# An early-fusion transformer block on one core: attention times v one chunk per step, position rows ahead of the scores, FFN matmuls between the last transposes

## The chip, the core and the metric

One core of a Trainium2 chip runs the whole block as one program. The metric is the device time of the program in microseconds (us), lower is better. A profile of one execution lies beside it, with its own time.

## What is computed

Two images (3 x 128 x 128) are cut into 256 patches each and become 256 rows of 192 features after rounding to 8-bit steps; 32 text rows follow each, so 288 rows per image. Then an attention layer and a feed-forward layer (FFN), both with a layer norm ahead and a residual:

```python
h = concat([tok(x), txt], axis=1)                  # 2 x 288 x 192
q, k, v = norm(h) @ Wq / 8, norm(h) @ Wk, norm(h) @ Wv     # 8 heads, 64, 64 and 96 wide
content = (q + rel_content_bias) @ k.T
pos     = relative_shift((q + rel_pos_bias) @ pos_k.T)     # pos_k = central_mask_embed @ Wpos
attn    = softmax(content + pos)
h = h + concat_heads(attn @ v) @ Wout + bout
h = h + gelu(norm(h) @ in_weight.T + in_bias) @ out_weight
```

## The kernel before

**Items.** All TensorE work is a list of items, made by `plan_items` (lines 50 to 146). Item number i writes PSUM bank i % 8, and each item names the engine that evicts it: "A" (ScalarE) or "V" (VectorE); where none is given, `add` (line 57) alternates them. TensorE walks the list strictly in order (lines 797 to 1018). Ahead of item i it waits until item i-8 is evicted. ScalarE and VectorE walk the same list and take their own evictions in order. So the list sets the order of all three engines.

**Attention tiles.** `attention_tiles` gives 18 tiles per image in the order of (t, head): for four heads of the first 128 queries (t=0), the same four heads of the next 128 queries (t=1), then one tile (2, group) that holds the 32 text queries of those four heads; then all that for heads 4 to 7. Tile g runs from 0 to 35. Its items are:
- "s", g: the scores, q times k (L920, or L929 for the text tile, in tiles of 32 columns). VectorE adds them to the position terms in `att` and finds the maximum (L705). ScalarE then takes the exponential (L520), without an item of its own, at the place of s in its walk. VectorE takes the reciprocal of the sums (L643), some tiles later. GpSimd multiplies by it (L497, L500).
- "x", g: the transposes of the weights (L936, two of 128 x 128, and L938 for a text tile), evicted into `attT`; "xt": the transposes of four tiles' text columns (L942), evicted into `attX`.
- "o", nth, c: weights times v of four heads for an image (nth = 0 to 3), one of three chunks c of 128 output columns. One item is 16 instructions (L969) in tiles of 32 columns. At c = 0 the text keys' part for all three chunks (L962, 24 instructions) runs first, so it also waits for the two banks that come next. An o item waits for every x and xt of its four heads.

s runs LAG = 4 steps ahead of x. In step g the plan adds the scores (four tiles at a time), then the items of `filler`, then x of tile g-4, an xt where four tiles are complete, and then, O_FIRST = 4 steps after a text tile's x, the three items of o.

**Position terms.** "aT", n (L895) transposes row tile n's position products, evicted with a mask (L560 on ScalarE, L694 on VectorE); n = 1, 2 belong to the first image, 3 and 4 to the second, 0 to the text rows of both. "T", b, c (L907, bf16) multiplies 16 of these rows with a mask of distances, and is evicted into `tpos` (L393). From there one DMA a band on SP's queue (L443) brings the rows of an image chunk to `att`, where the scores of the tile need them; the text rows of the first image go over GpSimd's queue (L401). T(0, c) come in bursts of six with two q or k items (L857) ahead of each. T(1, c) waits for aT 3 or 4. The first image's scores s 0 to 3 follow T(0, 17).

**The end.** "y", n (L980, L986) is the output projection of row tile n; VectorE evicts it, takes the moments and normalises (L620) after GpSimd's root (L475). "x2T", n (L849) transposes the normalised rows, evicted by ScalarE. "f1", group, m (L996) is one of six column blocks of the FFN's first matmul: group 0 is the first image's 256 rows and needs x2T 1 and 2, group 1 the rest. "f2", n (L1006, L1014) is the second matmul. `early` puts y 1, y 2, x2T 1 and x2T 2 into the attention steps; `tail` is a list written out by hand.

Before, the order around the places that the change touches is this:

```
... q(0,3) k(0,3) T x6 | s0 s1 s2 s3 aT3 aT4 q(1,0) k(1,0) | T(1,0) T(1,4) T(1,1) T(1,5) T(1,2) T(1,6) T(1,3) ...
... x9 k(1,3) x10 x11 x12 xt o(0,0) o(0,1) o(0,2) s17 x13 s18 s19 s20 s21 x14 x15 ...
... s22 to s25 x18 x19 x20 x21 xt o(1,0) o(1,1) o(1,2) s26 ...
... x27 y2 x28 x29 x30 xt o(2,0) o(2,1) o(2,2) s35 x31 x32 x33 x2T1 x34 xt x2T2 x35 f1(0,0) f1(0,1)
    o(3,0) o(3,1) o(3,2) f1(0,2) f1(0,3) y0 y3 y4 f1(0,4) f1(0,5) f2(1) x2T3 x2T4 x2T0 f2(2) f1(1,0) ...
```

Of the kernel before, what the change touches and what calls it, by code (L numbers as in the profile page):

```python
# [15 lines left out]
EPS = 1e-5  # L16


O_FIRST = 4


def chunk_strips(c):


    place = [(c, 0), (c, 32), (c, 64)]
    place.insert(3 - c, (3, 32 * c))
    return place
BURST = 6
# [3 lines left out]
def attention_tiles(H):  # L32


    tiles = []
    for g in range(H // 4):
        tiles += [(t, h) for t in range(2) for h in range(4 * g, 4 * g + 4)]
        tiles.append((2, g))
    return tiles


def band_order(CHUNKS):


    half = (CHUNKS - 2) // 2
    image = [t * half + c + 4 * up for t in range(2) for c in range(half // 2) for up in range(2)]
    return image + list(range(CHUNKS - 2, CHUNKS))


def plan_items(B, H, PAIRS, CHUNKS, HID, VH, LAG):  # L50

    items = []
    turn = [0]

    def add(kind, *key, eng=None):
        if eng is None:
            eng = "AV"[turn[0] % 2]
            turn[0] += 1  # L60
        items.append((kind, key, eng))

    tiles = attention_tiles(H)
    per = len(tiles)

    add("peak", eng="V")
    add("posg", eng="A")
    for n in (1, 2):
        add("tok", n, eng="V")
    add("xnT", 0, eng="A")  # L70
    add("vt", 0, eng="A")
    add("xnT", 1, eng="A")
    add("vt", 1, eng="A")
    add("v", 1, 0, eng="A")
    for n in (3, 4):
        add("tok", n, eng="V")
    add("xnT", 2, eng="A")
    add("wa", eng="A")
    add("v", 2, 0, eng="A")
    for n in (1, 2):  # L80
        add("v", n, VH - 1, eng="V")
    add("ta", eng="V")
    for n in (3, 4):
        add("xnT", n, eng="A")
    add("q", 0, 0, eng="A")
    for n in (3, 4):
        add("v", n, VH - 1, eng="V")
        add("aT", n - 3, eng="A")
    add("q", 0, 1, eng="A")
    add("aT", 2, eng="V")  # L90
    fill = [("k", 0, 0), ("k", 0, 1)]
    fill += [(kind, 0, p) for p in range(2, PAIRS) for kind in "qk"]
    order = band_order(CHUNKS)
    for n, c in enumerate(order):
        if n % BURST == 0:
            for it in fill[0:2]:
                add(*it)
            fill = fill[2:]
        add("T", 0, c)

    def bands(a, z):
        return [("T", 1, c) for c in order[a:z]]

    filler = {0: [("aT", 3), ("aT", 4), ("q", 1, 0), ("k", 1, 0)], 1: bands(0, 4),
              2: bands(4, 8) + [("q", 1, 1)], 3: [("k", 1, 1)] + bands(8, 10), 4: bands(10, 14), 5: bands(14, 18),
              6: [("v", 3, 0)], 7: [("v", 4, 0)], 8: [("q", 1, 2)], 10: [("k", 1, 2)], 12: [("q", 1, 3)],
              14: [("k", 1, 3)]}

    G = B * per

    early = {per + LAG + 8: ("y", 1), per + LAG + 9: ("y", 2), G + LAG - 3: ("x2T", 1), G + LAG - 2: ("x2T", 2)}
    engines = {"y": "V", "x2T": "A", "f1": "A", "f2": "V"}
    ready = []
    for g in range(G + LAG):
        if g < G and tiles[g % per][0] == 2:
            add("s", g, eng="V")
        elif g < G and tiles[g % per][1] % 4 == 0:
            for q in range(4):
                add("s", g + q, eng="V")
        for it in filler.get(g, []):  # L120
            add(*it)
        if g >= LAG:
            b, n = divmod(g - LAG, per)
            t, h = tiles[n]
            add("x", g - LAG)
            if t < 2 and h % 4 == 3:
                add("xt", b, h // 4, t)
            if ready and ready[0][0] <= g:
                nth = ready.pop(0)[1]
                for c in range(3):  # L130
                    add("o", nth, c)
            if t == 2:
                ready.append((g + O_FIRST, b * H // 4 + h))
        if g in early:
            add(*early[g], eng=engines[early[g][0]])

    f1 = [("f1", 0, m) for m in range(HID)]
    tail = []
    for _, nth in ready:
        tail += [f1.pop(0), f1.pop(0)] + [("o", nth, c) for c in range(3)] + [f1.pop(0), f1.pop(0)]  # L140
    tail += [("y", 0), ("y", 3), ("y", 4)] + f1
    tail += [("f2", 1), ("x2T", 3), ("x2T", 4), ("x2T", 0), ("f2", 2)]
    tail += [("f1", 1, m) for m in range(HID)] + [("f2", 3), ("f2", 0), ("f2", 4)]
    for it in tail:
        add(*it, eng=engines.get(it[0]))
    return items


def early_fusion_kernel(nc, xpat, txt, wpat, tok_b, wq, wqT, wk, wv, wout, bout, wpos, cols, w1, w2,
# [5 lines left out]
    N = NP + NT  # L155
# [5 lines left out]
    H = HDK // DK  # L161
    HDV = wv.shape[2]
    DV = HDV // H
    HID = w1.shape[2] // 128
# [15 lines left out]
    LAG = 4  # L180
# [5 lines left out]
    G = B * PER  # L186
    assert NP == 2 * TP and NT == 32 and U * H == 128 and STRIP * H == 32 and SPLIT * NB <= NS and H % 4 == 0 and B == 2

    items = plan_items(B, H, PAIRS, CHUNKS, HID, VH, LAG)
    index = {(kind, *key): i for i, (kind, key, _) in enumerate(items)}  # L190

    with ExitStack() as ctx:
        def sb(name, shape, dt=F32):
            return ctx.enter_context(nc.sbuf_tensor(name, shape, dt))

        def sem(name):
            return ctx.enter_context(nc.semaphore(name))

        psum = ctx.enter_context(nc.psum_tensor("psum", [128, 8, 512], F32))

        early = sb("early", [128, max(KT * BP + KT * D, HID * NP)])
# [26 lines left out]
        h = sb("h", [TP, NTILES, D])  # L228
# [18 lines left out]
        aT = sb("aT", [KA, B, CHUNKS, 128], BF16)  # L247
# [25 lines left out]
        emptied = {"A": sem("emptied_by_act"), "V": sem("emptied_by_dve")}  # L273
# [32 lines left out]
        emptied_upto = []  # L306
        count = {"A": 0, "V": 0}
        for _, _, e in items:
            count[e] += 1
            emptied_upto.append(count[e])  # L310
# [100 lines left out]


        ROOT_AT = sum(kind == "s" for kind, _, _ in items[:index["y", 2]]) - 2
        NORM_AT = index["y", 2] + 4
        while items[NORM_AT][2] != "V":
# [374 lines left out]
        def _(pe):  # L790
# [6 lines left out]
            for i, (kind, key, eng) in enumerate(items):  # L797
# [39 lines left out]
                elif kind == "tok":  # L837
                    n = key[0]
                    b = (n - 1) // 2
# [4 lines left out]
                elif kind in ("xnT", "x2T"):  # L844
                    n = key[0]
# [5 lines left out]
                elif kind in ("q", "k"):  # L851
                    b, p = key
# [6 lines left out]
                elif kind == "v":  # L859
                    n, half = key  # L860
# [14 lines left out]
                elif kind == "vt":  # L875

                    b = key[0]
# [8 lines left out]
                elif kind == "aT":  # L886
                    n = key[0]
# [9 lines left out]
                elif kind == "T":  # L897

                    b, c = key
# [9 lines left out]
                elif kind == "s":  # L909

                    b, n = divmod(key[0], PER)
# [19 lines left out]
                elif kind == "x":  # L931
                    g = key[0]
# [6 lines left out]
                elif kind == "xt":  # L939
                    b, grp, t = key  # L940
                    pe.wait_ge(weights_done, weights_upto(b * PER + tiles.index((t, 4 * grp + 3))))
                    last = nc.tensor.transpose(bank[:, 0:TP], textw[:, (b * H // 4 + grp) * 2 + t, :], idf[:])  # L942
                elif kind == "o":


                    nth, c = key
                    b, a = divmod(nth, H // 4)
# [7 lines left out]

                    if c == 0:

                        for ahead in (1, 2):
                            pe.wait_ge(emptied[items[i + ahead - 8][2]], emptied_upto[i + ahead - 8])
                        for cc in range(3):  # L960
                            for q, (hh, d0) in enumerate(chunk_strips(cc)):
                                nc.tensor.matmul(psum[q * 32:(q + 1) * 32, (i + cc) % 8, 0:N],  # L962
                                                 v[hh * NT:(hh + 1) * NT, b * JT + 2, a * DV + d0:a * DV + d0 + 32],
                                                 attX[hh * NT:(hh + 1) * NT, nth % 2, :], start=True, stop=False)
                    for j in range(2):
# [5 lines left out]
                elif kind == "y":  # L971
                    n = key[0]
# [4 lines left out]
                    for c in range(OC if n else OC // 2):  # L977
                        if n:
                            b, c0 = (n - 1) // 2, (n - 1) % 2 * TP
                            last = nc.tensor.matmul(bank[:, 0:D], oT[b][:, c, c0:c0 + TP], wo_s[:, c, :],  # L980
                                                    start=(c == 0), stop=(c == OC - 1))
                        else:

                            for q in range(2 * B):
                                half, b = divmod(q, B)
# [4 lines left out]
                elif kind == "f1":  # L990
                    group, m = key
# [6 lines left out]
                elif kind == "f2":  # L998
                    n = key[0]
# [8 lines left out]
                    else:  # L1008

                        for m in range(HID // 2):  # L1010
                            wait_emptied(pe, "f1", group, HID // 2 + m)
                            for q in range(2 * B):
                                half, b = divmod(q, B)
# [77 lines left out]
```

## Time and profile before

| | us |
|---|---|
| median of 3 runs (134.97 to 135.24) | 135.2 |
| the profiled execution | 134.94 |
| its span, first to last instruction | 133.1 |
| TensorE busy (matmuls) | 123.9 (93%) |
| VectorE busy | 66.8 (50%) |
| ScalarE busy | 63.8 (48%) |
| GpSimd busy | 39.5 (30%) |

In the profile PE is TensorE, PEld its weight loads, DVE VectorE, ACT ScalarE, POOL GpSimd and SP SyncE. A row of the timeline has the start in us, the length in us, the engine, the line of the kernel, the operation, out<-in, the tile and shape, and how many instructions were merged; the bracket at its end is the engine's idle time before the row and the instruction that is taken to have ended it. Matmuls overlap, so a row's length is more than the time until the next one may start: the difference between the starts of two rows is what counts. The inferred releaser is the last one by the profile; where that had long been done, it was another.

### The profile page before, as it was taken

What the parts mean: (1) busy time and instruction counts of PE and PEld (TensorE: products, weight loads), DVE (VectorE), ACT (ScalarE), POOL (GpSimd) and SP (SyncE); (2) the same over time, 40 slices, a digit from 0 to 9 for tenths busy, and PEclk for the clock granted to TensorE, in tenths of its full rate; (3) what the DMA queues carried; (4) which work ended last, traced back from release to release, by engine and by line L of the source; (5) the groups of instructions that cost most, each with busy time, mean ns of one, the idle gap of its engine ahead of it and who ended that gap; (6) DMA issues with size and microseconds to landing.
All of it is one profiled execution on the core that took longest, in us unless ns stands there. A gap on an engine that the chain in (4) does not pass through costs nothing.

```text
span 133.1 us, 3418 instructions
## 1 busy us (share of the span) xinstructions
PE 123.9 (93%) x1183; PEld 79.8 (60%) x1183; DVE 66.8 (50%) x263; ACT 63.8 (48%) x204; POOL 39.5 (30%) x99
## 2 busy tenths in 40 slices
PE   6999999999998897999799889999969999999992
PEld 2354765466665653666455545776455679886881
DVE  2699319656459476486718634666530233510041
ACT  2112322784559867366916963954277210314400
POOL 6313073000029426063806841837050000300000
DMA  3999991000786968841000000000000000010011
GB/s 103 243 279 232 360 272 39 0 5 0 205 231 185 202 170 228 226 119 49 0 0 7 0 0 5 2 0 0 5 0 0 5 0 0 0 34 30 0 32 44
DMA packets 8192, 11.03 MB, mean 83 GB/s; under 512 B 1408, under 2 KB 6752, under 8 KB 8176
## 3 DMA queue, kind: packets, MB, share of 16 engines
q1 hardware_dynamic: 7552, 10.11, 28.0%
q10 hardware_dynamic: 336, 0.34, 1.2%
q0 software_dynamic: 288, 0.36, 1.1%
q8 instruction: 10, 0.16, 0.5%
q14 instruction: 6, 0.05, 0.1%
HBM read 5.06 MB, written 0.44 MB: 41 GB/s over the span
## 4 chain that ended last, share of the span: by engine, by line
PE 82%; DVE 5%; ACT 5%; POOL 3%; issue 3%; ACTq 0%
PE psum L857 10%; PE psum L969 9%; PE psum L996 9%; PE psum L871 9%; PE psum L794 7%; PE psum L1006 6%; PE psum L980 6%; PE psum L936 5%; PE psum L920 5%; PE psum L907 3%; DVE att L705 3%; ACT att L520 3%; PE psum L962 2%; POOL att L500 2%; PE psum L849 2%
## 5 line engine op out<-in xcount | busy, mean ns | idle before, releaser
L520 ACT ACTIVATE att<-att,nmax 128x288 f32<-128x288 f32 x36 | 18.9, 525 | 8.9 <-DVE nmax L705 8.9
L705 DVE CUSTOM_DVE_ANT_0 att<-psum,att 128x288 f32<-128x288 f32 x36 | 15.7, 446 | 5.2 <-PE psum L929 3.3
L497 POOL TENSOR_SCALAR textw<-att,rsum 128x32 f32<-128x32 f32 x32 | 9.3, 290 | 27.6 <-DVE rsum L643 27.6
L500 POOL TENSOR_SCALAR att<-att,rsum 128x256 f32<-128x256 f32 (+1 forms) x36 | 17.2, 480 | 1.0 <-DVE rsum L643 1.0
L936 PE MATMUL psum<-idf,att 128*128 128x128 f32 x72 | 13.5, 285 | 2.2 <-ACT attT L354 1.0
L936 PEld LDWEIGHTS psum<-idf,att 128*128 128x128 f32 x72 | 8.0, 141 | 9.5 <-issue 4.8
L996 PE MATMUL psum<-xnT,w_s 96*128 96x256 f32 (+1 forms) x48 | 12.5, 409 | 0.2 <-ACT xnT L529 0.2
L871 PE MATMUL psum<-wv_s,xnT 96*128 96x384 f32 (+2 forms) x32 | 12.6, 524 | 0.0
L969 PE MATMUL psum<-attT,v 128*32 128x288 f32 x192 | 12.5, 408 | 0.0
L475 POOL TENSOR_TENSOR rstd<-vareps,neghalf 128x1 f32<-128x1 f32 (+2 forms) x6 | 4.4, 726 | 26.3 <-DVE vareps L614 26.3
L794 PE MATMUL psum<-warm 128*128 128x512 bf16 x29 | 9.8, 478 | 1.2 <-DVE act_dummy L587 1.2
L996 PEld LDWEIGHTS psum<-xnT,w_s 96*128 96x128 f32 x48 | 8.9, 190 | 3.2 <-DVE attX L370 0.5
L920 PE MATMUL psum<-kc,qc 64*128 64x288 f32 x64 | 10.3, 430 | 0.0
L857 PE MATMUL psum<-xnT,wq_s 96*128 96x288 f32 x32 | 9.7, 425 | 0.0
L969 PEld LDWEIGHTS psum<-attT,v 128*32 128x32 f32 x192 | 6.0, 109 | 6.2 <-issue 2.0
L857 PE MATMUL psum<-xnT,wk_s 96*128 96x288 f32 x32 | 9.0, 409 | 0.0
L401 POOL DMA_DIRECT2D att<-tpos x8 | 4.0, 513 | 16.1 <-ACT tpos L393 16.1
L980 PE MATMUL psum<-wo_s,oT 128*128 128x192 f32 x48 | 8.5, 330 | 0.0
L715 DVE COPY oT<-psum 128x288 f32<-128x288 f32 x5 | 2.3, 457 | 12.2 <-PE psum L969 12.2
L907 PE MATMUL psum<-mask,aT 128*32 128x288 bf16 x144 | 6.2, 289 | 2.1 <-ACT aT L560 1.2
L980 PEld LDWEIGHTS psum<-wo_s,oT 128*128 128x128 f32 x48 | 7.7, 190 | 0.5 <-issue 0.5
L572 ACT COPY oT<-psum 128x288 f32<-128x288 f32 x7 | 2.8, 398 | 10.9 <-PE psum L969 10.9
(112 smaller groups left out, 198.8 us busy)
## 6 DMA issues: line engine op xcount, KB each, us to landing
att<-tpos SPq DMA_DIRECT2D x32, 144.0 KB, 2.7
w_s<-in_w SPq DMA_DIRECT2D x2, 576.0 KB, 12.8
wv_s<-in_wv SPq DMA_DIRECT2D x1, 576.0 KB, 7.7
wo_s<-in_wout SPq DMA_DIRECT2D x1, 576.0 KB, 10.8
attT<-in_bucket_mask SPq DMA_DIRECT2D x1, 447.5 KB, 10.7
wqT_s<-in_wqT SPq DMA_DIRECT2D x1, 386.0 KB, 8.5
wq_s<-in_wq SPq DMA_DIRECT2D x1, 384.0 KB, 9.5
wk_s<-in_wk SPq DMA_DIRECT2D x1, 384.0 KB, 10.0
```

The lines of the kernel that those rows point to most:

```text
L500: nc.gpsimd.tensor_scalar(e, e, rsum[:, g:g + 1], 1.0, ALU.mult, ALU.mult).then_inc(weights_done, 1)
L520: nc.scalar.activation(e, e, ACT.Exp, bias=nmax[:, g:g + 1], scale=-1.0, accum_out=esum[:, g:g + 1]).then_inc(exp_done, 1)
L705: last = nc.vector.tensor_tensor_reduce(e, bank[:, 0:N], e, -1.0, BIG, ALU.add, ALU.min, nmax[:, g:g + 1])
L794: nc.tensor.matmul(bank, warm[:, 0:128], warm[:], start=True, stop=True)
L857: last = nc.tensor.matmul(bank[:, 0:N], w_s[:, k, p * 128:(p + 1) * 128], xnT[:, k, b * N:b * N + N], start=(k == 0), stop=(k == KT - 1))
L871: last = nc.tensor.matmul(bank[:, 0:width], xnT1[0:rows, k, first_query(n):first_query(n) + TP], wv_s[0:rows, k, half * VW:half * VW + width],
L907: last = nc.tensor.matmul(bank[32 * q:32 * q + 32, 0:N], aT[:, b, c, 32 * q:32 * q + 32], mask[:, first:first + N], start=True, stop=True)
L920: last = nc.tensor.matmul(bank[:, 0:N], qc[half, hh // 2, c0:c0 + TP], kc[half, hh // 2, keys], start=True, stop=True)
L936: last = nc.tensor.transpose(bank[:, j * TP:(j + 1) * TP], e[:, j * TP:(j + 1) * TP], idf[:])
L969: last = nc.tensor.matmul(bank[q * 32:(q + 1) * 32, 0:N], v[:, b * JT + j, d0:d0 + 32], attT[:, (b * H + hh) % RING, j, :], start=False, s ...
L980: last = nc.tensor.matmul(bank[:, 0:D], oT[b][:, c, c0:c0 + TP], wo_s[:, c, :], start=(c == 0), stop=(c == OC - 1))
L996: last = nc.tensor.matmul(bank[:, 0:width], w1_s[:, k, m * 128:(m + 1) * 128], xnT[:, k, c0:c0 + width], start=(k == 0), stop=(k == KT - 1))
```

## The change

- The o items of a group come one per step: chunk c of a text tile's group is due 2 + c steps after its x, in place of all three at 4 steps. The banks of the three chunks are no longer neighbours, so the text keys' part at chunk 0 looks up the three banks and waits for their last users.
- aT 3 and aT 4 are moved from behind s3 into the second and third burst of T(0, c), each behind the q and k items.
- x2T 1 and x2T 2 come three steps earlier, and group 0's f1 0 to 3 follow in the last four steps, between the x items; f1 4 comes ahead of o(3, c), f1 5 behind y4.
- Items behind an inserted one take the other evicting engine where they alternate.

The order after:

```
... q(0,2) k(0,2) aT3 T x6 | q(0,3) k(0,3) aT4 T x6 | s0 s1 s2 s3 q(1,0) k(1,0) | T(1,0) ...
... x9 k(1,3) x10 o(0,0) x11 o(0,1) x12 xt o(0,2) s17 x13 ...
... s22 to s25 x18 x19 o(1,0) x20 o(1,1) x21 xt o(1,2) s26 ...
... x27 y2 x28 o(2,0) x29 o(2,1) x30 xt o(2,2) x2T1 s35 x31 x2T2 x32 f1(0,0) x33 f1(0,1) x34 xt f1(0,2) x35
    f1(0,3) f1(0,4) o(3,0) o(3,1) o(3,2) y0 y3 y4 f1(0,5) f2(1) x2T3 x2T4 x2T0 f2(2) f1(1,0) ...
```

```diff
@@ -16,7 +16,7 @@
 EPS = 1e-5
 
 
-O_FIRST = 4
+O_FIRST, O_STEP = 2, 1
 
 
 def chunk_strips(c):
@@ -96,19 +96,24 @@
             for it in fill[0:2]:
                 add(*it)
             fill = fill[2:]
+            if n:
+                add("aT", 2 + n // BURST)
         add("T", 0, c)
 
     def bands(a, z):
         return [("T", 1, c) for c in order[a:z]]
 
-    filler = {0: [("aT", 3), ("aT", 4), ("q", 1, 0), ("k", 1, 0)], 1: bands(0, 4),
+    filler = {0: [("q", 1, 0), ("k", 1, 0)], 1: bands(0, 4),
               2: bands(4, 8) + [("q", 1, 1)], 3: [("k", 1, 1)] + bands(8, 10), 4: bands(10, 14), 5: bands(14, 18),
               6: [("v", 3, 0)], 7: [("v", 4, 0)], 8: [("q", 1, 2)], 10: [("k", 1, 2)], 12: [("q", 1, 3)],
               14: [("k", 1, 3)]}
 
     G = B * per
 
-    early = {per + LAG + 8: ("y", 1), per + LAG + 9: ("y", 2), G + LAG - 3: ("x2T", 1), G + LAG - 2: ("x2T", 2)}
+    f1 = [("f1", 0, m) for m in range(HID)]
+    early = {per + LAG + 8: [("y", 1)], per + LAG + 9: [("y", 2)], G - 2: [("x2T", 1)], G - 1: [("x2T", 2)]}
+    for g in range(G, G + LAG):
+        early[g] = [f1.pop(0)]
     engines = {"y": "V", "x2T": "A", "f1": "A", "f2": "V"}
     ready = []
     for g in range(G + LAG):
@@ -126,18 +131,13 @@
             if t < 2 and h % 4 == 3:
                 add("xt", b, h // 4, t)
             if ready and ready[0][0] <= g:
-                nth = ready.pop(0)[1]
-                for c in range(3):
-                    add("o", nth, c)
+                add("o", *ready.pop(0)[1:])
             if t == 2:
-                ready.append((g + O_FIRST, b * H // 4 + h))
-        if g in early:
-            add(*early[g], eng=engines[early[g][0]])
-
-    f1 = [("f1", 0, m) for m in range(HID)]
-    tail = []
-    for _, nth in ready:
-        tail += [f1.pop(0), f1.pop(0)] + [("o", nth, c) for c in range(3)] + [f1.pop(0), f1.pop(0)]
+                ready += [(g + O_FIRST + O_STEP * c, b * H // 4 + h, c) for c in range(3)]
+        for it in early.get(g, []):
+            add(*it, eng=engines[it[0]])
+
+    tail = [f1.pop(0)] + [("o", nth, c) for _, nth, c in ready]
     tail += [("y", 0), ("y", 3), ("y", 4)] + f1
     tail += [("f2", 1), ("x2T", 3), ("x2T", 4), ("x2T", 0), ("f2", 2)]
     tail += [("f1", 1, m) for m in range(HID)] + [("f2", 3), ("f2", 0), ("f2", 4)]
@@ -955,11 +955,12 @@
 
                     if c == 0:
 
-                        for ahead in (1, 2):
-                            pe.wait_ge(emptied[items[i + ahead - 8][2]], emptied_upto[i + ahead - 8])
+                        banks = [index["o", nth, cc] for cc in range(3)]
+                        for later in banks[1:]:
+                            pe.wait_ge(emptied[items[later - 8][2]], emptied_upto[later - 8])
                         for cc in range(3):
                             for q, (hh, d0) in enumerate(chunk_strips(cc)):
-                                nc.tensor.matmul(psum[q * 32:(q + 1) * 32, (i + cc) % 8, 0:N],
+                                nc.tensor.matmul(psum[q * 32:(q + 1) * 32, banks[cc] % 8, 0:N],
                                                  v[hh * NT:(hh + 1) * NT, b * JT + 2, a * DV + d0:a * DV + d0 + 32],
                                                  attX[hh * NT:(hh + 1) * NT, nth % 2, :], start=True, stop=False)
                     for j in range(2):
```

## Rows read from the trace of the kernel before

**Rows 1.** The page, its busy times: us (share of the span) and instructions of each engine.

```profile
PE 123.9 (93%) x1183; PEld 79.8 (60%) x1183; DVE 66.8 (50%) x263; ACT 63.8 (48%) x204; POOL 39.5 (30%) x99
```

**Rows 2.** The timeline of TensorE, 37 to 44 us.

```profile
37.46 0.92 PE L907 MATMUL psum<-mask,aT 128*32 128x288 bf16 x24
...
39.48 1.08 PE L895 MATMUL psum<-idb,a 128*32 128x128 bf16 x64
...
43.89 1.30 PE L907 MATMUL psum<-mask,aT 128*32 128x288 bf16 x32 [1.20 <-ACT aT L560]
```

**Rows 3.** The timeline of VectorE, 37 to 43 us.

```profile
37.94 1.19 DVE L393 COPY tpos<-psum 128x288 f32<-128x288 f32 x3
39.62 0.46 DVE L705 CUSTOM_DVE_ANT_0 att<-psum,att 128x288 f32<-128x288 f32 x1 [0.49 <-PE psum L920]
...
41.38 1.22 DVE L694 TENSOR_TENSOR aT<-psum,own 128x1024 bf16<-128x1024 bf16 x1
```

**Rows 4.** The timeline of ScalarE, 42 to 44 us.

```profile
42.21 1.53 ACT L560 ACTIVATE aT<-psum,own 128x256 bf16<-128x256 bf16 x4
43.64 0.47 ACT L534 ACTIVATE qc<-psum,colv 128x256 f32<-128x256 f32 x1
```

**Rows 5.** The bands' DMAs of line 443, issued from 30 to 39 us.

```profile
DMA to landing us min/median/max: 2.5/2.7/4.2
```

**Rows 6.** The timeline of TensorE, 66 to 71 us.

```profile
66.09 0.75 PE L962 MATMUL psum<-attX,v 32*32 32x288 f32 x24 [0.56 <-DVE attX L370]
66.77 3.12 PE L969 MATMUL psum<-attT,v 128*32 128x288 f32 x48
69.70 0.67 PE L929 MATMUL psum<-kc,qz 128*32 128x288 f32 x8
70.30 0.44 PE L936 MATMUL psum<-idf,att 128*128 128x128 f32 x2
70.67 1.24 PE L920 MATMUL psum<-kc,qc 64*128 64x288 f32 x8
```

**Rows 7.** The timeline of ScalarE, 65 to 67 us.

```profile
65.48 0.92 ACT L354 COPY attT<-psum 128x256 f32<-128x256 f32 x3
```

**Rows 8.** The timeline of TensorE, at o1's start.

```profile
77.64 0.75 PE L962 MATMUL psum<-attX,v 32*32 32x288 f32 x24 [0.51 <-DVE attT L354]
```

**Rows 9.** The timeline of VectorE, the eviction of s25.

```profile
76.31 0.44 DVE L705 CUSTOM_DVE_ANT_0 att<-psum,att 128x288 f32<-128x288 f32 x1
```

**Rows 10.** The timeline of TensorE, 90 to 116 us.

```profile
90.67 0.82 PE L936 MATMUL psum<-idf,att 128*128 128x128 f32 x6
91.33 0.27 PE L942 MATMUL psum<-idf,textw 128*128 128x128 f32 x1
...
95.13 0.67 PE L929 MATMUL psum<-kc,qz 128*32 128x288 f32 x8
...
97.39 0.41 PE L936 MATMUL psum<-idf,att 128*128 128x128 f32 x2 [1.00 <-ACT attT L354]
...
105.01 1.99 PE L996 MATMUL psum<-xnT,w_s 96*128 96x256 f32 x8
106.93 1.18 PE L986 MATMUL psum<-wo_s,oT 128*32 128x192 f32 x24
...
112.05 1.89 PE L996 MATMUL psum<-xnT,w_s 96*128 96x256 f32 x8
113.78 2.12 PE L1006 MATMUL psum<-w_s,early 128*128 128x192 f32 x12
115.89 0.93 PE L849 MATMUL psum<-idf,xn 128*96 128x128 f32 x6
```

**Rows 11.** The timeline of ScalarE, behind the last exponential.

```profile
96.90 0.35 ACT L354 COPY attT<-psum 128x256 f32<-128x256 f32 x1
```

**Rows 12.** The timeline of VectorE, 105 to 116 us.

```profile
105.14 0.46 DVE L715 COPY oT<-psum 128x288 f32<-128x288 f32 x1 [1.48 <-PE psum L969]
...
115.36 0.96 DVE L620 TENSOR_SCALAR xn<-h,meanvar,rstd 128x192 f32<-128x192 f32 x3 [1.29 <-POOL rstd L475]
```

## Prediction

> **What bounds the kernel now.** I read the page's busy times first, then the time-ordered instructions of TensorE, and for each of its gaps those of the engine named there. TensorE is busy 123.9 of 133.1 us [rows 1], so 9.2 us are idle, both ends of the span included. The idle stretches that the change touches are few: 1.20 us ahead of the second image's position rows [rows 2], 0.56 and 0.51 us ahead of two of the four attention-times-v bursts [rows 6, 8], and 1.00 us ahead of x33, one of the last weights' transposes [rows 10]. TensorE takes its items strictly in order, so with equal work the time changes only by what happens to such stretches, by new ones, and by what one kind of matmul costs when it follows another. The change adds and drops no matmul. I replay TensorE's order from one fixed point to the next.
>
> **Part 1, the transposes aT3 and aT4 moved ahead of s0 to s3.** They are 1.0 us of TensorE between the scores and q(1,0) (1.08 less what overlaps, [rows 2]); T(1,0) then waits 1.20 us for ScalarE's eviction of aT3, which had queued behind four exponentials [rows 4]. That wait goes. What is late next? T(1,3), the seventh of the eight T items, reuses the bank of q(1,0), whose eviction follows the same four exponentials on ScalarE. These follow VectorE's evictions of s0 to s3, which begin at 39.62 [rows 3]. After the change VectorE has, ahead of s0, the eviction of aT4 (1.22 us) and behind it three T bands (1.19 us). aT4 ends on TensorE at about 37.46 + 1.0 = 38.5 (the T block that began at 37.46 is now after it), VectorE starts on it at 38.6, ends at 39.85, has the bands done at 41.0, and s0 begins 1.4 late. ScalarE no longer has aT3 (43.64 - 42.21 = 1.43 us) between the exponentials and q(1,0). So q(1,0)'s eviction starts at 42.21 + 1.4 = 43.6 instead of 43.64. T(1,3) and all behind it gain 0.05 to 0.1 us: **-0.1**. The 1.20 us of idle time is not won, it is moved, partly to s1 (which now waits for aT4's bank) and mostly to T(1,3). The engines' alternation also flips for a few items (q(0,3) to VectorE, k(0,3) to ScalarE), before 38 us where VectorE has room. The DMA queues: SP's band of chunk 7 leaves some 0.4 us later, as its eviction now stands behind aT3's on ScalarE; with a landing of 2.7 to 4.2 us [rows 5] it is there by 40 to 41.1, and s0 isn't taken before 41.0. POOL's text bands start about 0.7 us later and are needed many us later. Bounds: the full 1.20 won (nothing late next), or 0.4 lost (a band that lands late, 4.2 instead of 2.7, cuts into s0).
>
> **Part 2, o0 split.** Before, x11, x12 and a text transpose lie ahead of o0, whose 3.61 us ([rows 6], 66.09 to 69.70) run in one go. After, the order is x10, o(0,0), x11, o(0,1), x12, text transpose, o(0,2), s17. The text matmuls of all three banks still run at the first chunk, so it waits for three banks; the third belonged to x9, which ScalarE evicts at 65.48 to 65.85 (the first of three copies [rows 7]), behind the exponentials of s13 to s16. Nothing moved can make that earlier, so o0 starts at about 66.0 instead of 66.09, now with 0.22 + 0.22 + 0.11 = 0.55 us of transposes still to do (0.22 a tile: 90.67 to 91.33 for three [rows 10]).
> Then the breaks. The o matmuls use tiles 32 columns wide, four at a time, the x transposes the full 128. [Rows 6] price a change of width: o0's image part is twelve groups of four in 2.93 us (66.77 to 69.70), 0.244 a group, so the eight instructions of s17 should take 0.49, but the transposes behind them start after 0.60; those two transposes then take 0.37 to the next tiled item against 0.22 among their like. That is 0.11 + 0.15 = **0.26 us for going full and back**. Each of o0, o1, o2 gets two more such breaks: 0.52. Part 2 is 0.55 + 0.52 - 0.09 = **+1.0**. All that follows hangs on s17 (VectorE's eviction, reciprocal, GpSimd, x15 and so on), so it is carried on.
> The Trainium skill's page "TensorEngine Tiling (Array Packing)", section Key Properties, has it that changing the tiling mode, not just the tile, drains TensorE. By that rule splitting a burst costs a drain each way, and the trace agrees (0.11 us on leaving). Without the rule and the breaks the sum would be 1.8 lower, which is rival B.
>
> **Part 3, o1.** Before it starts at 77.64 [rows 8] behind x20, x21 and a text transpose. After it stands behind x19 and needs the bank of s25, which VectorE evicts at 76.31 to 76.75 [rows 9]. It starts at 76.9, 0.76 earlier, with 0.55 of transposes and 0.52 of breaks still ahead of s26: **+0.3**.
>
> **Part 4, o2 to the FFN.** y2 ends at 90.67 as before, apart from the shift so far. (VectorE normalises for x2T1 behind the fourth item after y2, now o(2,1): done by about 95.2, and x2T1 comes at 95.7, so it isn't held.) Between there and s35 come two breaks for o2 (0.52), and the transposes x2T1 (0.22), which also stand between tiled items (0.26): s35 starts 1.0 late, at 96.1 instead of 95.13 [rows 10]. Behind s35 the first FFN matmuls f1(0,0) now stand ahead of x33, whose wait was the 1.00. But f1 waits for the eviction of x2T2, and ScalarE takes that after the exponential of tile 35, which waits for s35. Before, ScalarE was done with that exponential and began its next eviction at 96.90, for 0.35 [rows 11]; TensorE went on at 97.39, 0.14 behind its end. After, that is 97.9, and f1(0,0) starts at 97.9 + 0.35 + 0.14 = 98.4: the filler has a wait of its own of 1.0 us. From there: five f1 tiles, of 0.87 (two in 1.73 [rows 10]) and 0.1 more, an estimate, for the first behind a wait, 4.45; x33, x34, x35 and a text transpose, 0.88; entry to tiled 0.1. o3 starts at 103.8 and, with o0's 3.6 and the way back to full width, is followed at 107.5.
> Next y0. Before, two f1 tiles lay between o3 and y0 and hid the eviction of o3's last chunk; now y0 follows at once and waits for VectorE: 0.13 until the eviction begins (105.01 to 105.14), 0.46 for it [rows 12] and 0.14 back. y0 starts at 108.2 instead of 106.93, and y4 ends at 113.3 instead of 112.05.
> Next x2T3. Its chain (y4, moments, GpSimd's root, normalising) ends on VectorE's first piece at 115.36 + 0.35 [rows 12], so TensorE may start at 115.84, 3.79 after y4's end. Before, two f1 tiles and f2(1) filled that to 0.05 us (115.89). After, one f1 tile has gone ahead of y0 and TensorE idles some 0.9. So x2T3 starts at 113.3 + 3.8 = 117.1: **+1.2** for this part, its s35 shift in it. Behind it nothing moves.
>
> **Sum.** -0.1 + 1.0 + 0.3 + 1.2 = +2.4 us. The profiled execution took 134.94 us with a span of 133.1, 0.26 below the median of 135.2; its rows are replayed, so the span goes to 135.5 and that execution to 137.3. Against the median it is 137.6. I take **137.5**.
>
> **Rivals.**
> A, faster: VectorE, ScalarE and GpSimd set the pace from o0 to the FFN, and TensorE's gaps there are their lag behind the bursts of 3.6 us. The gaps named above, part 1's left out, are 2.07 us together; of the rest of the 9.2 I put one more here. If spreading lets the others keep up, these 3.1 go and the breaks (1.8) come on top: -1.3, with the tail +0.2 and part 1 (-0.1), -1.2 in all, 134.0. It decides from where less than 1.3 us of gaps is left between o0 and the FFN. For it: for most of a burst the others have nothing new to evict. Against it: every gap but two hangs on a score's eviction, and no score moves ahead of an o chunk that stood before it.
> B: the breaks cost nothing, as the matmuls' ends are modelled. Seven breaks less: +0.6, 135.8. Against: starts, not ends, were used.
> C: part 1 wins its whole stall, as s0's eviction gets past the T bands: +1.3, 136.5.
> D: each chunk has its own list of waits. The gaps of 0.56 and 0.51 ahead of o0 and o1 stand where the named releasers do not matter to o, while o2 (TensorE ahead of its waits) has none. If such a list shows at the later chunks of o0 to o2 too, up to six times 0.5, half of that gives +3.9, 139.0.
> E: nothing gets measurably different, since FFN tiles do cover the exponential's wait and breaks are half as dear; that needs two terms wrong at once.
>
> **How the numbers follow.** Forecast (136.8 to 138.2) 0.55; A 0.07; B 0.11; C 0.12; D 0.11; E 0.04. The range that leaves out A, E and half of D is 135.7 to 138.8. 0.2% (0.27 us) is about what a measurement of this kernel can tell from no change. Faster than that: A, 0.07, and a little of E, 0.08; within it 0.05; slower 0.87.
>
> **What would show it.** T(1,0) without a wait and T(1,3) starting within 0.2 us of its old time (43.89 and six T items of 1.30/8, so 44.9); s0's eviction at about 41.0; o0's text matmuls at 66.0 less the shift so far, and s17 1.0 later than before; the pair of transposes between two chunks taking 0.47 to 0.5 from one tiled start to the next; s35 some 2.2 later than before in all; a gap of about 1 us before the first f1, one of 0.7 before y0 and one of 0.9 before the last three x2T. It would be wrong if ScalarE reaches q(1,0) well before 43.5, if x transposes between o chunks show no extra time, or if f1(0,0) starts at once behind x32.

## The result and the profile after

The changed kernel takes 138.0 us (137.88 to 138.38), the kernel before 135.19: ratio 1.022 (1.019 to 1.024), 2.8 us slower. The forecast was 137.5 us (136.8 to 138.2), that is +2.4. The profiled execution took 138.38 us with a span of 136.6. With most of these kernels the granted TensorE clock falls for a stretch in some executions, which take some per cent longer; the ratios leave these out, and where the only profile is of such an execution (aT_only, before_maxwaits, ffn_cover) I read rows outside that stretch.

Busy times of the changed kernel's page, as [rows 1]:

```profile
PE 125.7 (92%) x1183; PEld 79.3 (58%) x1183; DVE 67.8 (50%) x265; ACT 63.3 (46%) x202; POOL 39.8 (29%) x99
```

The work is the same, 1183 matmul instructions; TensorE is idle 10.9 us in place of 9.2 and "busy" 1.8 longer. By my reading the latter holds the tile-width breaks, seven of some 0.3 us: overlapping matmuls that follow each other more slowly still count as busy.

The time until the first band T(0,0) differs from profile to profile (31.48 in that of before, 31.95 here), though the items ahead of it are the same. So I measure all places from that row on. Timelines of TensorE, before and then after, first and last rows of that count:

```profile
31.48 0.93 PE L907 MATMUL psum<-mask,aT 128*32 128x288 bf16 x24
...
128.42 2.22 PE L1006 MATMUL psum<-w_s,qc 128*128 128x192 f32 x12
```

```profile
31.95 0.92 PE L907 MATMUL psum<-mask,aT 128*32 128x288 bf16 x24
...
131.88 2.22 PE L1007 MATMUL psum<-w_s,qc 128*128 128x192 f32 x12
```

That is 96.94 before and 99.93 after: **+2.99 us** on the path, against +2.8 between the medians.

**Part 1.** After, TensorE, VectorE and ScalarE around the position rows ([rows 2 to 4] are their like):

```profile
43.67 0.92 PE L907 MATMUL psum<-mask,aT 128*32 128x288 bf16 x24
44.88 0.43 PE L907 MATMUL psum<-mask,aT 128*32 128x288 bf16 x8 [0.29 <-ACT qz L538]
```

```profile
39.09 1.23 DVE L694 TENSOR_TENSOR aT<-psum,own 128x1024 bf16<-128x1024 bf16 x1 [0.67 <-PE psum L895]
40.23 1.18 DVE L393 COPY tpos<-psum 128x288 f32<-128x288 f32 x3
41.33 0.45 DVE L705 CUSTOM_DVE_ANT_0 att<-psum,att 128x288 f32<-128x288 f32 x1
```

```profile
43.91 0.46 ACT L534 ACTIVATE qc<-psum,colv 128x256 f32<-128x256 f32 x1
```

T(1,0) starts without a wait and T(1,3) waits for q(1,0), as forecast. s0 is evicted 1.24 us later by the common count (41.33 - 31.95 against 39.62 - 31.48), behind aT4 and three bands without a pause (forecast 1.4), and so ScalarE reaches q(1,0) 0.20 earlier (43.91 - 31.95 against 43.64 - 31.48; forecast 0.04). s4, behind the bands and q(1,1), starts 0.28 earlier (47.81 - 31.95 against 47.62 - 31.48; forecast 0.1).

**Parts 2 and 3.** TensorE after, from x10 to s17 and at o1 ([rows 6, 8]):

```profile
64.21 0.38 PE L936 MATMUL psum<-idf,att 128*128 128x128 f32 x2
66.24 0.75 PE L963 MATMUL psum<-attX,v 32*32 32x288 f32 x24 [1.65 <-ACT attT L354]
66.92 1.18 PE L970 MATMUL psum<-attT,v 128*32 128x288 f32 x16
68.03 0.44 PE L936 MATMUL psum<-idf,att 128*128 128x128 f32 x2
68.40 1.18 PE L970 MATMUL psum<-attT,v 128*32 128x288 f32 x16
...
70.97 0.67 PE L929 MATMUL psum<-kc,qz 128*32 128x288 f32 x8
...
78.31 0.75 PE L963 MATMUL psum<-attX,v 32*32 32x288 f32 x24 [1.12 <-DVE nmax L705]
...
83.04 0.67 PE L929 MATMUL psum<-kc,qz 128*32 128x288 f32 x8
```

o0 waits for an attT eviction of ScalarE, o1 for a score's eviction, 1.65 and 1.12 us. From one chunk to the next, with a pair of transposes between, it is 68.40 - 66.92 = 1.48; the chunk alone was 2.93/3 = 0.98 and the pair 0.22. A break is 0.28 here, 0.26 in the forecast.

**Part 4.** TensorE after, s35 to the last x2T ([rows 10]):

```profile
97.97 0.69 PE L929 MATMUL psum<-kc,qz 128*32 128x288 f32 x8
...
100.26 1.10 PE L997 MATMUL psum<-xnT,w_s 96*128 96x256 f32 x4 [0.79 <-ACT xnT L529]
...
105.92 0.75 PE L963 MATMUL psum<-attX,v 32*32 32x288 f32 x24 [0.22 <-issue]
106.59 3.12 PE L970 MATMUL psum<-attT,v 128*32 128x288 f32 x48
110.39 1.18 PE L987 MATMUL psum<-wo_s,oT 128*32 128x192 f32 x24 [0.67 <-DVE oT L715]
...
115.50 1.03 PE L997 MATMUL psum<-xnT,w_s 96*128 96x256 f32 x4
...
119.34 0.93 PE L849 MATMUL psum<-idf,xn 128*96 128x128 f32 x6 [0.86 <-DVE xn L620]
```

The three gaps forecast are there, ahead of the first f1, of y0 and of x2T3: 0.79, 0.67 and 0.86 (forecast 1.0, 0.7 and 0.9). So is one of 0.22 ahead of o3 that I had not counted.

### The profile page after: what moved, and what is told of

Its sections match the earlier page's. It is cut to its first block, busy times and chain, and to the rows that moved or that the text cites. A ratio compares the mean times of both kernels' runs of the same rounds, so it can differ in the third digit from the quotient of the medians.

```text
span 136.6 us, 3418 instructions
## 1 busy us (share of the span) xinstructions
PE 125.7 (92%) x1183; PEld 79.3 (58%) x1183; DVE 67.8 (50%) x265; ACT 63.3 (46%) x202; POOL 39.8 (29%) x99
## 4 chain that ended last, share of the span: by engine, by line
PE 60%; issue 14%; ACT 8%; DMA 6%; DVE 6%; POOL 3%; POOLq 1%; DVEq 0%; ACTq 0%
PE psum L871 9%; PE psum L857 9%; PE psum L970 7%; ACT att L520 7%; PE psum L997 5%; PE psum L1007 5%; PE psum L936 4%; PE psum L920 3%; PE psum L981 3%; DMA early<-in_xpat 3%; PE psum L794 3%; DMA att<-tpos 3%; DVE att L705 2%; PE psum L849 2%; PE psum L929 2%
## 5 line engine op out<-in xcount | busy, mean ns | idle before, releaser
L936 PE MATMUL psum<-idf,att 128*128 128x128 f32 x72 | 14.2, 287 | 0.4 <-POOL att L500 0.4
L970 PE MATMUL psum<-attT,v 128*32 128x288 f32 x192 | 13.7, 411 | 0.0
L920 PE MATMUL psum<-kc,qc 64*128 64x288 f32 x64 | 11.0, 431 | 0.0
L354 ACT COPY attT<-psum 128x256 f32<-128x256 f32 x19 | 6.7, 367 | 9.0 <-PE psum L936 8.9
L715 DVE COPY oT<-psum 128x288 f32<-128x288 f32 x8 | 3.7, 458 | 14.3 <-PE psum L970 14.3
L970 PEld LDWEIGHTS psum<-attT,v 128*32 128x32 f32 x192 | 5.2, 109 | 6.0 <-issue 2.9
L871 PEld LDWEIGHTS psum<-wv_s,xnT 96*128 96x128 f32 (+1 forms) x32 | 5.7, 190 | 3.7 <-issue 2.2
```

The source lines that it names most:

```text
L871: last = nc.tensor.matmul(bank[:, 0:width], xnT1[0:rows, k, first_query(n):first_query(n) + TP], wv_s[0:rows, k, half * VW:half * VW + width],
L920: last = nc.tensor.matmul(bank[:, 0:N], qc[half, hh // 2, c0:c0 + TP], kc[half, hh // 2, keys], start=True, stop=True)
L936: last = nc.tensor.transpose(bank[:, j * TP:(j + 1) * TP], e[:, j * TP:(j + 1) * TP], idf[:])
L970: last = nc.tensor.matmul(bank[q * 32:(q + 1) * 32, 0:N], v[:, b * JT + j, d0:d0 + 32], attT[:, (b * H + hh) % RING, j, :], start=False, s ...
```

## The experiments

Each is compared with the kernel before, run with it on the same chip. "On the path" is the count from T(0,0) to the last f2 in one profile, 96.94 before.

| run | ratio (95%) | on the path |
|---|---|---|
| the change | 1.022 (1.019 to 1.024) | +2.99 |
| o_only | 1.014 (1.011 to 1.018) | +1.88 |
| aT_only | 0.998 (0.996 to 1.001) | -0.14 |
| ffn_only | 1.008 (1.005 to 1.011) | +1.17 |
| o_whole_gated | 1.022 (1.017 to 1.027) | +2.70 |
| o_whole | 1.000 (0.999 to 1.002) | +0.04 |
| after_maxwaits | 1.018 (1.013 to 1.022) | +2.59 |
| before_maxwaits | 0.996 (0.994 to 0.997) | -0.72, from s4 on |
| aT3_only | 0.997 (0.995 to 1.000) | -0.06 |
| aT3_third | 0.996 (0.993 to 0.999) | -0.34 |
| ffn_cover | one time only | +0.51, from x28 to the last x2T |
| o_whole_max | 0.984 (0.980 to 0.989) | -1.84 |
| both | 0.982 (0.977 to 0.988) | -2.06 |

**One part at a time.** o_only has the attention-times-v hunks of the diff alone, aT_only the two aT hunks, ffn_only the x2T and f1 hunks.

> The kernel before with the attention-times-v split alone (one chunk per step, from two steps after the text tile); position rows, x2T and f1 as before. Theory (late banks plus changes of tile width): o0 starts at its old time with 0.55 us of transposes still to do and two breaks of 0.26 more (+1.0), o1 waits for s25's eviction (+0.3 by the prediction; the changed kernel's trace has +0.5), o2 has two more breaks (+0.5): 1.8 to 2.1 us slower than before, 137.0 to 137.3. Rival (breaks cost nothing, only the late banks count): 0.3 to 0.5 slower. Rival (spreading lets the other engines keep up): faster than before by up to 1 us.

> The kernel before with aT3 and aT4 alone moved ahead of the scores. Theory (the wait is only moved from T(1,0) to T(1,3), behind the exponentials, as VectorE takes s0 after aT4 and three bands): 0.1 to 0.3 us faster, 134.9 to 135.1, s0's eviction 1.4 us later than before. Rival (the stall of 1.20 is won): 1.1 to 1.2 us faster, 134.0.

> The kernel before with x2T1, x2T2 and the f1 items alone moved as in the change. Theory: x2T1 between tiled items puts s35 0.5 us later, f1(0,0) waits for ScalarE behind the last exponential in place of x33's wait, y0 waits 0.7 and x2T3 0.9 us: 0.9 us slower, 136.1. Rival (the moved matmuls fill the wait of 1.00 and nothing else waits): 1.0 us faster, 134.2.

The three add up: 1.88 - 0.14 + 1.17 = 2.91 of 2.99. o_only has the same gaps ahead of o0 and o1 as the changed kernel; its TensorE timeline:

```profile
66.41 0.75 PE L960 MATMUL psum<-attX,v 32*32 32x288 f32 x24 [1.66 <-ACT attT L351]
...
78.35 0.75 PE L960 MATMUL psum<-attX,v 32*32 32x288 f32 x24 [1.12 <-DVE nmax L702]
```

aT_only (135.02 us) can't be told from no change by its times; a stall of 1.20 won (134.0) is ruled out. ffn_only fell 0.2 beyond what was expected, with the changed kernel's four gaps (0.79, 0.22, 0.67, 0.86). Splitting o is two thirds of the loss, the FFN part the rest.

**o_whole_gated: breaks against late banks.** The changed kernel with each group's chunks together again, where the first chunk was, holding it back by the same evictions:

```diff
-O_FIRST, O_STEP = 2, 1
+O_FIRST, O_STEP = 2, 0
-            if ready and ready[0][0] <= g:
+            while ready and ready[0][0] <= g:
...
+                        if nth < 3:
+                            wait_emptied(pe, *(("x", 9), ("s", 25), ("x", 27))[nth])
```

> The changed kernel, but each group's three chunks in one go at the place of the first, with the same releasers as in the changed kernel (x9, s25 and x27 evicted) waited for by name. The start of o0 and o1 is as in the changed kernel; only the number of times that TensorE goes from full-width to 32-column tiles falls, by one each for o0 and o1 and by two for o2 with x2T1. Theory (0.26 us a break): 1.0 us faster than the changed kernel, so 1.8 slower than before, 137.0. Rival (a break costs nothing, the order and the banks do it all): as the changed kernel, 2.8 slower than before, 138.0.

By its median (138.18 us) this is the rival's result: no gain. But its four times lie between 137.5 and 139.1 us, two of them 0.5 below the changed kernel's median, so the ratio can't tell half a us. Its TensorE timeline tells more:

```profile
32.64 0.92 PE L907 MATMUL psum<-mask,aT 128*32 128x288 bf16 x24
...
67.09 0.75 PE L965 MATMUL psum<-attX,v 32*32 32x288 f32 x24 [1.86 <-ACT attT L354]
...
71.51 0.69 PE L929 MATMUL psum<-kc,qz 128*32 128x288 f32 x8
...
79.09 0.75 PE L965 MATMUL psum<-attX,v 32*32 32x288 f32 x24 [1.34 <-DVE nmax L705]
...
83.51 0.69 PE L929 MATMUL psum<-kc,qz 128*32 128x288 f32 x8
...
98.02 0.39 PE L849 MATMUL psum<-idf,xn 128*96 128x128 f32 x2 [0.26 <-DVE xn L620]
```

From o0's start to s17 it takes 4.42 us, 4.73 in the changed kernel; from o1's to s26 4.42 and 4.73 too. So a break less is worth 0.31 each time. But the gaps ahead grew by 0.21 and 0.22, as my added wait stands ahead of two others in the list, and x2T1 now waited 0.26 for its rows. On the path 0.29 remained of the 1.04 expected. The breaks do cost something, but the run does not price all of them, because the edit itself brought waits. It prices a wait, too: behind x9's eviction the changed kernel has none left in o0's list and this one two, so one that is already met takes about 0.105 us, an estimate from the 0.21.

**o_whole: the late banks.** The same without the three added lines.

> The changed kernel with each group's three chunks in one go at the place of the first and no wait for x9 or s25 (their three banks are neighbours again, freed earlier). Against the run with the same order that waited for x9, s25 and x27 by name. Theory (the late banks hold o0 and o1 back): o0 starts 1.2 us and o1 0.9 us earlier relative to it, so 2.1 us faster than it, about 0.6 us slower than before, 135.8. Rival (the engines behind TensorE set the pace, so an earlier o only makes the next gap longer): 137 to 138.

```profile
31.84 0.92 PE L907 MATMUL psum<-mask,aT 128*32 128x288 bf16 x24
...
64.35 0.74 PE L963 MATMUL psum<-attX,v 32*32 32x288 f32 x24
...
75.64 0.75 PE L963 MATMUL psum<-attX,v 32*32 32x288 f32 x24 [0.65 <-issue]
```

o0 starts 32.5 us behind T(0,0) instead of 34.45, without a gap, and o1 43.8 instead of 46.45. The run is 2.66 us shorter on the path than the gated one and level with the kernel before (135.2 us), though it still has the FFN part's loss. What costs is waiting at the first chunk for the third chunk's bank, which spreading pushed three items on, to one whose eviction isn't done. The rival (an early o only lengthens the next gap) is out: the whole 2.6 arrived at the end.

**The lists of waits.** Ahead of each o item the kernel waits for nine x, two xt, two v, one vt and the banks, each by itself. Evictions of one engine come in order, so the highest count of each engine says the same:

```diff
-                            wait_emptied(pe, "x", b * PER + n)
-                        wait_emptied(pe, "xt", b, a, t)
...
+                    for e in "AV":
+                        upto = [emptied_upto[n] for n in need if items[n][2] == e]
+                        if upto:
+                            pe.wait_ge(emptied[e], max(upto))
```

> The kernel before, but an o item waits once for each evicting engine, for the highest count it needs, in place of up to 17 waits in a row; what is waited for is the same. Theory (TensorE's queue works off its waits one by one, and where it isn't ahead that shows): the gap of 0.51 ahead of o1 goes, that of 0.56 ahead of o0 shrinks by 0.1 to 0.4 as x9's eviction is due at about the same time: 0.6 us faster, 134.6. Rival (the gaps are evictions that are late): no difference.

134.46 us, 0.996: expected 134.6. Its TensorE timeline at o0 and o1, where [rows 6, 8] have 0.56 and 0.51:

```profile
68.70 0.75 PE L964 MATMUL psum<-attX,v 32*32 32x288 f32 x24 [0.43 <-DVE attX L370]
...
79.47 0.27 PE L942 MATMUL psum<-idf,textw 128*128 128x128 f32 x1
79.67 0.74 PE L964 MATMUL psum<-attX,v 32*32 32x288 f32 x24
```

The gap ahead of o1 is gone: nothing was late there, TensorE's queue was only reading its list. That of o0 lost 0.13; the rest is x9's eviction. From s4 to the last f2 it takes 80.08 us (50.36 to 130.44), 80.80 before (47.62 to 128.42): the 0.6 of these two gaps and little else.

> The changed kernel with one wait per evicting engine ahead of each o item in place of up to 17. Theory (o0 and o1 wait for the evictions of x9 and s25, behind which one wait is left of the list; only the gap of 0.22 ahead of o3 is the list): 0.2 to 0.4 us faster than the changed kernel, 2.5 slower than before, 137.7. Rival (the lists of the separated chunks are what the change pays): 1 us or more faster than the changed kernel, 137.0 or less.

137.66 us. The path is 0.40 shorter than the changed kernel's, 0.09 of it by o0 and 0.38 by o3:

```profile
32.28 0.93 PE L907 MATMUL psum<-mask,aT 128*32 128x288 bf16 x24
...
66.48 0.75 PE L964 MATMUL psum<-attX,v 32*32 32x288 f32 x24 [1.61 <-DVE kc L676]
...
78.56 0.75 PE L964 MATMUL psum<-attX,v 32*32 32x288 f32 x24 [1.12 <-DVE nmax L705]
...
105.87 0.74 PE L964 MATMUL psum<-attX,v 32*32 32x288 f32 x24
```

The gap of 0.22 ahead of o3 is gone, those ahead of o0 and o1 stay. So lists at the separated chunks (my rival D) are not what the change pays. With short lists in both it costs 3.2 us (137.66 against 134.46, on two chips), not 2.8, as the lists cost the kernel before 0.6 and the change 0.4.

**ffn_cover: the cover of y0 and x2T3.** ffn_only with f1 2 ahead of o3, f1 3 behind it, f1 4 and 5 behind y4.

> The kernel with the FFN part alone of the change, but f1 2 only ahead of o3, f1 3 between o3 and y0, and f1 4 and 5 behind y4. Theory (the loss of that part is the cover taken from y0 and x2T3): the gaps of 0.67 and 0.86 us ahead of these go, one of about 0.5 comes ahead of o3: 1.3 us faster than the part alone, so 0.2 faster than before, 135.0 (134.8 to 135.3). Rival (the loss is the later s35 and the wait of the first f1): as the part alone, 1.1 slower than before, 136.3.

Only one of its times counts, 135.47 us, so no ratio is given. The stretch from x28 to the last x2T took 25.73 us (95.03 to 120.76; 25.22 before, 26.30 in ffn_only). The gaps ahead of y0 and x2T3 went, as expected; 0.6 came back in place of 1.3, as this one appeared ahead of o3. TensorE and ScalarE:

```profile
104.82 0.27 PE L938 MATMUL psum<-idf,att 128*32 128x128 f32 x1
107.01 0.75 PE L962 MATMUL psum<-attX,v 32*32 32x288 f32 x24 [1.05 <-ACT early L576]
```

```profile
105.13 0.37 ACT L358 COPY attT<-psum 128x256 f32<-128x256 f32 x1
105.40 0.73 ACT L361 COPY attX<-psum 32x32 f32<-32x32 f32 x4
```

The activation named has no bearing on o3. x35's transposes end at 105.09, ScalarE evicts them at once, until 106.13, and o3 starts 0.88 us behind that. In ffn_only and in the changed kernel it is 0.88 and 0.89 us (103.00 to 103.88, 105.03 to 105.92). x35 is the last of the nine x in o3's list and seven waits follow: seven of 0.105 and the 0.14 from an eviction's end to the matmul (97.25 to 97.39 in [rows 10, 11]) are 0.88, an estimate. So from x35's last transpose to o3 some 1.9 us pass, and the f1 items between them must fill that: two leave 0.22 open, one leaves 1.05. Neither theory had this term.

**aT3_only and aT3_third: what holds s0.** aT3 alone is moved, into the second burst of bands or the third, and aT4 stays behind s3.

```diff
+            if n == BURST:                 # aT3_third: n == 2 * BURST
+                add("aT", 3, eng="A")
...
```

> The kernel before with aT3 alone moved ahead of the scores; aT4 stays behind s3 and is evicted by VectorE after the scores, as before. Theory (what kept T(1,3) late in the change was aT4's eviction and the bands ahead of s0 on VectorE): s0 is evicted at most 0.4 us later than before, q(1,0) about 1 us earlier, and s4 then waits for the bands' DMAs: 0.6 us faster than before (0.4 to 1.1), 134.6. Rival (T(1,3) was held by something else): 0 to 0.3 faster, as with both moved.

> The kernel before with aT3 alone moved, into the third burst, so that its eviction on ScalarE comes behind the bands of chunks 3 and 7 and not ahead of them. Theory (with aT3 in the second burst the band of chunk 7 left late and s0 and s4 waited for the bands' DMAs, which ate the gain): s0 is evicted at its old time, T(1,3) starts 0.9 us earlier and s4 too: 0.8 us faster than before, 134.3. Rival (the bands' DMAs, one each 0.64 us on SP's queue, set s4's time whatever comes before): 0 to 0.2 faster.

Both gained less than expected, 0.6 and 0.8: by the medians 0.4 and 0.5 (134.72 against 135.09, 134.69 against 135.16), on the path 0.06 and 0.34. The profile of aT3_only is of the longest of the times that count, 135.28 us, so the path may show too little of its gain. VectorE at s0, first with aT3 in the second burst, then in the third:

```profile
40.96 0.46 DVE L707 CUSTOM_DVE_ANT_0 att<-psum,att 128x288 f32<-128x288 f32 x1 [0.93 <-DMA att<-tpos]
```

```profile
40.56 0.46 DVE L707 CUSTOM_DVE_ANT_0 att<-psum,att 128x288 f32<-128x288 f32 x1 [0.78 <-DMA att<-tpos]
```

With aT4's eviction out of the way, s0 waits for the last band's DMA, 0.9 and 0.7 us past its old place (31.90 and 31.69 are their T(0,0)). In the third burst the band of chunk 7 is evicted at its old time, yet the bands issued then took longer to land:

```profile
DMA to landing us min/median/max: 3.4/3.6/3.8
```

against 2.6 to 2.7 for those before it. So in part 1 two things stand close behind each other: VectorE's order and the bands. Why the landings lengthen stays open: from 34 to 41 us the trace of aT3_third has no DMA but these bands and 0.03 MB of instruction fetches.

**A version that beats both.** o_whole_max is before_maxwaits with `O_FIRST = 2` for 4, one number; both adds aT3_third.

> The kernel before with O_FIRST = 2 in place of 4 (the three chunks stay together, two steps earlier) and one wait per evicting engine ahead of them; position rows, x2T and f1 as before. Theory (neighbouring banks are free early, no tile-width breaks inside, TensorE not held by a list of waits): o0 starts some 1.9 us and o1 2 us earlier than before with three transposes behind them; 1.3 us faster than before, 133.8. Rival (the pace is set elsewhere, an early o moves the gaps): 0.3 faster or less.

> The two edits together: o in one go two steps earlier with one wait per engine, and aT3 in the third burst. Theory: the gains add up, as they lie behind each other on TensorE's path: 2.1 us faster than before, 133.1. Rival for the second part: 1.3 faster, 133.8.

133.35 us (0.984) and **132.84 us (0.982)**, 2.3 us below the kernel before and 5.2 below the change. The second edit added 0.2 us on the path and 0.5 by the medians, but the intervals overlap. o_whole_max's TensorE at o1:

```profile
74.22 0.66 PE L936 MATMUL psum<-idf,att 128*128 128x128 f32 x4
74.80 0.74 PE L964 MATMUL psum<-attX,v 32*32 32x288 f32 x24
```

The list alone was o_whole's gap of 0.65 ahead of o1. Of the 1.8 us, the short lists are 0.6 (before_maxwaits) and, by difference, the earlier o the rest.

## Why the prediction held, point by point

By the common count, shift against the kernel before at four places:

| step | forecast | measured |
|---|---|---|
| part 1, to s4 | -0.1 | -0.28 |
| part 2, to s17 | +1.0 | +1.08 |
| part 3, to s26 | +0.3 | +0.51 |
| part 4, to x2T3 | +1.2 | +1.67 |
| sum | +2.4 | +2.98 |

- **Part 1** was right in its mechanism: the stall moves to T(1,3) behind VectorE's later s0. Its size was a little off: 0.28 won, as s0 came 1.24 late and not 1.4, slightly more than the 0.2 within which the prediction wanted T(1,3) to stay. aT_only has the same 0.28 at s4 and keeps 0.14 of it at the end. That the bands would be no limit was only just true: aT3_only shows them 0.9 us behind the old place.
- **Part 2** was right, and o_whole shows its cause, the third bank. The break's price, 0.26, measured 0.28 and 0.31. The Trainium skill's page "TensorEngine Tiling (Array Packing)", section Key Properties, states that a change of tiling mode drains TensorE; the trace agrees in sign, with the 0.11 us more on the way out of the narrow tiles [rows 6].
- **Part 3** was mis-sized by 0.2: o1 came 0.60 earlier relative to s17, not 0.76, and its two breaks took 0.56.
- **Part 4** was right in each of its three gaps. Mis-sized was the step from the first f1 to o3, "o3 starts at 103.8": 5.66 us, not 5.4. The 0.22 of idle time in it is the list of waits behind x35's eviction. I had priced such lists only in rival D, for o0 to o2, and taken TensorE to be ahead of them elsewhere. The other 0.2 us that part 4 came out too low are small misses: s35 0.09 later than forecast, o3 to y0 0.07, y4 to x2T3 0.04.
- **Rivals.** A (others set the pace) is refuted by o_whole: an earlier o carried through in full. B (breaks free) is out by the two 0.31. C is out by aT_only. D has the right mechanism, the lists, in the wrong places: they cost the kernel before 0.6 us, and the change 0.4, of it 0.3 at o3 and 0.1 at o0. E (no measurable change) is out by the result.
- **Luck.** The steps add up to +2.4 where the path shows +2.98, a quarter more. All four have the right sign, but the end came out closer than the steps, as part 1 won 0.2 more than forecast and so took back some of what parts 3 and 4 lost, and the medians lie 2.8 and not 3.0 us apart.

## What to carry to other kernels

Before an item is spread over a fixed-order queue, look up who evicts the last buffer it needs in the new place, and where that engine's queue is then: moving the same block whole and shortening its wait lists won 1.8 us (0.6 of it by the lists alone), splitting it lost 1.9. A matmul moved into a gap fills it only if its own input isn't behind the same event, and it leaves uncovered what it covered where it stood. Where several waits are on one counter that only rises, wait once for the highest.

## What was not expected of the hardware

TensorE's queue takes visible time to work off waits that are already met, about 0.105 us each by the estimate above. Lists of up to 17 showed as 0.51 us ahead of o1 in the kernel before, put down by the profile to an eviction that had nothing to do with it, and as 0.65 "issue" in o_whole; with one wait per engine there is no gap at that place. The bands' DMAs, all of one size, took 2.6 to 2.7 us to land or 3.4 to 3.8 within 3 us of each other, enough to set when the first score is evicted.
